# Moving attention tiles in two halves by query tile, one more group by moves, and a reordered head

### Which function is being tuned?

```python
mod = (silu(c) @ wmod).reshape(1, 6, 1, -1)
sa, ca, ga, sb, cb, gb = (mod[:, i] for i in range(6))
ga = (2 * (ga >= 0) - 1) * maximum(abs(ga), 0.25)      # gb alike
h = layernorm(x) * (1 + ca) + sa
qkv = einsum('bse,ehd->bshd', h, w_qkv)                # 16 heads, D = 64
probs = softmax(where(tril, q @ k.T / sqrt(64), -big))
x = x + ga * einsum('bqhd,hde->bqe', probs @ v, w_out)
h = layernorm(x) * (1 + cb) + sb
expert = argmax(h @ Wr.T + br)
x = x + gb * (relu(h @ W1[expert].T + b1[expert]) @ W2[expert].T + b2[expert])
```

### Which lines change?

Three things change. (1) A move is made in two halves, one for each query tile u of the group: `staged` and `turned_far` get an outer index u, each half is issued when its two shuffles are done, by both queues, and the shuffle of a half waits only for the same half of the move before. In a half the tiles of one partition lie side by side, so that one row of a DMA is far(g) x 64 numbers, not far(g) pieces of 128. (2) Group 3 is added to the groups with moves, with four of its eight tiles; some constants of the scheduler change. (3) In the head, the small vector c is loaded first and the weights wmod last; TensorE makes the two modulation columns that h needs first, then turns the first tokens, and makes the other columns later; VectorE reads those two columns out after the first four normalised tiles; and the projection of the first pair waits for the part of hT that it reads.

```diff
@@ -21,17 +21,17 @@
 CHUNKS = 4
 PT_SLOTS = 5
 STAGED = 5
-FAR = {4: 4, 5: 5, 6: 5, 7: 5}
+FAR = {3: 4, 4: 4, 5: 5, 6: 5, 7: 5}
 FAR_BUFS = 2
 ISSUE = 650.0
-LAND = 4000.0
-PV_BATCH = 4
-SCORE_LEAD = 1.4
-SCORE_TILES = 16.0
-TAKE_ACT = -800.0
-TAKE_DVE = 600.0
-ADD_DVE = 1000.0
-PROJ_LEAD = 2.5
+LAND = 4200.0
+PV_BATCH = 8
+SCORE_LEAD = 1.5
+SCORE_TILES = 24.0
+TAKE_ACT = -1500.0
+TAKE_DVE = 900.0
+ADD_DVE = 0.0
+PROJ_LEAD = 2
 NE = 8
 SMALLS_AT = 60000.0
 W_LAND = 9500.0
...
@@ -194,7 +194,7 @@
             return max(self.turned_at(key), at("value", p, key[2] // 4), free)
         if kind == "shuffle":
             m = self.move_no[p, g]
-            return max(at("exp", *key), self.move_at(m - 1)[1] if m else 0.0)
+            return max(at("exp", *key), self.move_at(m - 1, key[2] // 2)[1] if m else 0.0)
         if kind == "out":
             return max(at("norm", p, g), self.ring_free())
         if kind == "back":
@@ -250,25 +250,25 @@
         free = self.at("norm", before // CHUNKS, before % CHUNKS) if before >= 0 else 0.0
         return max(self.at("sum", p, g) + PUT, free)
 
-    def move_at(self, m):
-
-        if m not in self.moved:
+    def move_at(self, m, u):
+
+        if (m, u) not in self.moved:
             p, g = self.moves[m]
-            begin = max(self.at("shuffle", p, g, r) for r in range(4))
+            begin = max(self.at("shuffle", p, g, 2 * u + r) for r in range(2))
             if m >= FAR_BUFS:
                 q, f = self.moves[m - FAR_BUFS]
                 begin = max(begin, self.at("pv", q, f, far(f) - 1))
-            if m:
-                begin = max(begin, self.move_at(m - 1)[0] + 8 * ISSUE)
+            if u or m:
+                begin = max(begin, self.move_at(m if u else m - 1, 1 - u)[0] + 8 * ISSUE)
             if begin >= NEVER:
                 return NEVER, NEVER
-            self.moved[m] = begin + HOP, begin + HOP + 8 * ISSUE + LAND
-        return self.moved[m]
+            self.moved[m, u] = begin + HOP, begin + HOP + 8 * ISSUE + LAND
+        return self.moved[m, u]
 
     def turned_at(self, key):
 
         p, g, j = key
-        return self.move_at(self.move_no[p, g])[1] if j < far(g) else self.at("take", *key)
+        return self.move_at(self.move_no[p, g], 1)[1] if j < far(g) else self.at("take", *key)
 
     def part_of(self, p, g):
 
...
@@ -456,8 +457,8 @@
         w_pair = sb("w_pair", [P, 2, 3, 2 * D])
         wo_pair = sb("wo_pair", [P, 2, E])
         probs = [sb("probs0", [P, 4, S - QG]), sb("probs1", [P, 4, S])]
-        staged = sb("staged", [P, STAGED, P // SQUARE, 4 * SQUARE])
-        turned_far = sb("turned_far", [P, FAR_BUFS, STAGED, P // SQUARE, 4 * SQUARE])
+        staged = sb("staged", [P, 2, P // SQUARE, STAGED, 2 * SQUARE])
+        turned_far = sb("turned_far", [P, FAR_BUFS, 2, P // SQUARE, STAGED, 2 * SQUARE])
         pT = sb("pT", [P, PT_SLOTS, BANK])
         rinv_b = sb("rinv_b", [P, 2, BANK])
         oT = sb("oT", [P, 2, BANK])
...
@@ -637,15 +640,15 @@
 
         def move_blocks(queue, key, landed):
 
-            p, g, a = key
+            p, g, u, a = key
             m = plan.move_no[p, g]
-            queue.wait_ge(shuffled, 4 * m + 4)
+            queue.wait_ge(shuffled, 4 * m + 2 * u + 2)
             if m >= FAR_BUFS:
                 q, f = plan.moves[m - FAR_BUFS]
                 queue.wait_ge(pv_done, plan.order[q, f, far(f) - 1] + 1)
             for b in range(P // SQUARE):
-                queue.dma_start(turned_far[b * SQUARE:(b + 1) * SQUARE, m % FAR_BUFS, 0:far(g), a, :],
-                                staged[a * SQUARE:(a + 1) * SQUARE, 0:far(g), b, :]).then_inc(landed[m % 2], 16)
+                queue.dma_start(turned_far[b * SQUARE:(b + 1) * SQUARE, m % FAR_BUFS, u, a, 0:far(g), :],
+                                staged[a * SQUARE:(a + 1) * SQUARE, u, b, 0:far(g), :]).then_inc(landed[u], 16)
 
         block = ctx.enter_context(nc.Block())
 
@@ -659,12 +662,11 @@
             def load_out(pair):
                 sp.dma_start(wo_pair[:, pair % 2, :], w_out_pairs[pair]).then_inc(wo_in[pair % 2], 16)
 
+            sp.dma_start(c_col[:], c_in.rearrange("a e -> e a")).then_inc(c_in_sb, 16)
             for c in range(NC):
                 sp.dma_start(x_sb[:, TPC * c:TPC * c + TPC, 0:E],
                              x_tiles[:, TPC * c:TPC * c + TPC, :]).then_inc(x_in[c], 16)
-                if c == 0:
-                    sp.dma_start(c_col[:], c_in.rearrange("a e -> e a")).then_inc(mod_in, 16)
-                    sp.dma_start(wmod_sb, wmod).then_inc(mod_in, 16)
+            sp.dma_start(wmod_sb, wmod).then_inc(mod_in, 16)
             load_pair(0)
             load_out(0)
             sp.dma_start(b1_rows[:], b1.rearrange("e (f p) -> (e f) p", p=P)).then_inc(small_in, 16)
...
@@ -837,31 +839,39 @@
         @block.tensor
         def _(pe):
 
+            def mod_columns(columns):
+                for j in columns:
+                    m = pe.matmul(ps_o[:, j:j + 1], wmod_sb[:, E * j:E * j + E], c_silu[:], start=True, stop=True)
+                return m
+
+            def turn_tokens(c):
+                pe.wait_ge(norm_ready, c + 1)
+                if c >= 2:
+                    pe.wait_ge(h_ready, c - 1)
+                for t in range(TPC):
+                    m = pe.transpose(ps_two[:, c % 2, P * t:P * t + P], x_normed[:, TPC * c + t, :], ident[:])
+                m.then_inc(turn_full, 1)
+
             pe.wait_ge(silu_done, 1)
-            for j in range(6):
-                pe.matmul(ps_o[:, j:j + 1], wmod_sb[:, E * j:E * j + E], c_silu[:], start=True, stop=True)
+            pe.wait_ge(mod_in, 16)
+            mod_columns((0, 1)).then_inc(mod_full, 1)
+            pe.wait_ge(ident_made, 5)
+            turn_tokens(0)
+            turn_tokens(1)
+            mod_columns((2, 3, 4, 5))
 
             pe.matmul(ps_o[:, E:2 * E], c_silu[:].to_broadcast([P, P]), wmod_sb[:, 5 * E:6 * E],
                       start=True, stop=True).then_inc(mod_full, 1)
-
-            def turn_tokens(base, tiles):
-                for c in range(NC):
-                    pe.wait_ge(norm_ready, base + c + 1)
-                    if c >= 2:
-                        pe.wait_ge(h_ready, base + c - 1)
-                    for t in range(TPC):
-                        m = pe.transpose(ps_two[:, c % 2, P * t:P * t + P], tiles[:, TPC * c + t, :], ident[:])
-                    m.then_inc(turn_full, 1)
-
-            pe.wait_ge(ident_made, 5)
-            turn_tokens(0, x_normed)
-            pe.wait_ge(h_ready, NC)
+            turn_tokens(2)
+            turn_tokens(3)
             for s in plan.pe:
                 p, g = s.key[0], s.key[1]
                 if s.kind == "proj":
                     c, j = s.key[1], s.key[2]
                     if c == 0 and j == 0:
                         pe.wait_ge(w_in[p % 2], 48 * (p // 2) + 48)
+                    if p == 0 and j == 0:
+                        pe.wait_ge(h_ready, c + 1)
                     if s.use:
                         pe.wait_ge(bank_free[s.bank], s.use)
                     if j < 2:
@@ -891,6 +901,8 @@
                     m.then_inc(bank_full[s.bank], 1)
                 elif s.kind == "turn":
                     j, n = s.key[2], plan.number[s.key]
+                    if n == 0:
+                        pe.wait_ge(h_ready, NC)
                     if j == far(g):
 
                         pe.wait_ge(exp_done, 4 * (p * GROUPS + g) + 4)
@@ -914,10 +926,12 @@
                     u0 = 0 if j <= 2 * g else 1
                     o_half = QG * (g % 2)
                     if j < far(g):
+                        m_no = plan.move_no[p, g]
                         if j == 0:
-                            for landed in (moved, moved_soft):
-                                pe.wait_ge(landed[plan.move_no[p, g] % 2], 128 * (plan.move_no[p, g] // 2) + 128)
-                        of_head = turned_far[:, plan.move_no[p, g] % FAR_BUFS, j, :, :].rearrange("p a (u h i) -> p h u a i", u=2, h=2)
+                            for u in range(2):
+                                pe.wait_ge(moved[u], 128 * m_no + 128)
+                                pe.wait_ge(moved_soft[u], 128 * m_no + 128)
+                        of_head = turned_far[:, m_no % FAR_BUFS, :, :, j, :].rearrange("p u a (h i) -> p h u a i", h=2)
                     else:
                         n = plan.number[s.key]
                         pe.wait_ge(turn_taken[n % TURN_BANKS], n // TURN_BANKS + 1)
...
@@ -1173,11 +1187,6 @@
                 dve.wait_ge(dve_chain, chained[0])
 
             dve.memset(br_row[:], 0.0).then_inc(br_cleared, 1)
-            dve.wait_ge(c_exp_done, 1)
-            link(dve.tensor_scalar(c_den[:], c_exp[:], 1.0, None, ALU.add))
-            link(dve.reciprocal(c_rec[:], c_den[:]))
-            dve.tensor_tensor(c_silu[:], c_rec[:], c_col[:], ALU.mult).then_inc(silu_done, 1)
-
             def take_stats(tiles, loads=None):
                 for t in tiles:
```

(53 more changed lines are left out.)

### What did one profiled run look like?

One profiled execution on the slowest core, in us unless ns is written; L12 is line 12 of the kernel. 1 busy time (PEld: TensorE's weight loads), 2 busy tenths in 40 slices (PEclk: granted clock), 3 DMA queues, 4 the chain that ended last, 5 costly groups with the idle time before them and its releaser, 6 DMA issues.

```text
span 999.1 us, 19063 instructions
## 1 busy us (share of the span) xinstructions
PE 931.2 (93%) x6243; PEld 678.9 (68%) x6243; DVE 758.2 (76%) x2413; ACT 639.7 (64%) x1170; POOL 253.9 (25%) x381
## 2 busy tenths in 40 slices
PE   3999999999999999999999999999999989979795
PEld 2676666776676667666766667766776666757795
DVE  4888858886788858885888588876888598883463
ACT  2876567765785657766766577665866665634473
POOL 0213222132121411322113221231132301216353
PEclk9999999999999999999999999999999999988798
DMA  3004530263024420543027302441052202356120
GB/s 80 12 12 117 105 78 9 73 145 75 21 51 108 100 51 15 127 92 78 12 70 154 77 9 73 108 90 39 21 121 60 70 6 54 66 147 182 44 62 16
DMA packets 110275, 70.63 MB, mean 71 GB/s; under 512 B 20647, under 2 KB 103379, under 8 KB 110178
## 3 DMA queue, kind: packets, MB, share of 16 engines
q1 hardware_dynamic: 97666, 47.35, 20.0%
q0 software_dynamic: 12512, 22.07, 9.4%
HBM read 18.21 MB, written 11.77 MB: 30 GB/s over the span
## 4 chain that ended last, share of the span: by engine, by line
PE 70%; DVE 15%; ACT 6%; issue 4%; DMA 2%; SPq 2%; DVEq 0%; POOLq 0%; POOL 0%; ACTq 0%
PE ps L926 21%; PE ps L889 18%; PE ps L900 16%; PE ps L868 4%; DVE probs L1270 4%; ACT probs L1115 3%; PE ps L939 2%; PE ps L1050 2%; PE ps L872 2%; DVE probs L1273 2%; DVE staged L1286 2%; PE ps L1061 2%; DVE k_both L1249 2%; DMA turned_far<-staged 2%; SPq L647 2%
## 5 line engine op out<-in xcount | busy, mean ns | idle before, releaser
L1115 ACT ACTIVATE probs<-probs,neg_max 128x128 f32<-128x128 f32 (+15 forms) x256 | 308.6, 1207 | 99.6 <-DVE neg_max L1277 96.6
L889 PE MATMUL ps<-k_both,q_both 128*128 128x512 f32 (+2 forms) x1280 | 352.2, 397 | 9.7 <-DVE accT L1333 3.9
L1123 ACT COPY pT<-ps 128x512 f32<-128x512 f32 (+1 forms) x353 | 184.3, 557 | 153.0 <-PE ps L900 150.0
L1270 DVE TENSOR_SCALAR_CACHE_REDUCE probs<-ps 128x512 f32<-128x512 f32 (+1 forms) x384 | 248.1, 666 | 32.9 <-PE ps L889 23.0
L889 PEld LDWEIGHTS ps<-k_both,q_both 128*128 128x128 f32 x1280 | 204.0, 190 | 76.8 <-issue 33.2
L647 POOL DMA_DIRECT2D turned_far<-staged x256 | 143.7, 570 | 396.9 <-DVE staged L1286 392.0
L900 PE MATMUL ps<-ident,probs 128*128 128x128 f32 x1568 | 222.7, 277 | 4.3 <-ACT probs L1115 3.2
L900 PEld LDWEIGHTS ps<-ident,probs 128*128 128x128 f32 x1568 | 186.1, 142 | 52.3 <-issue 18.7
L926 PE MATMUL ps<-pT,v_sb 128*64 128x256 f32 (+1 forms) x1696 | 197.8, 371 | 3.9 <-ACT pT L1123 3.8
L926 PEld LDWEIGHTS ps<-pT,v_sb 128*64 128x64 f32 x1696 | 109.3, 136 | 83.5 <-issue 23.3
L793 POOL CAST k_both<-k_both 64x1024 fp32r<-64x1024 f32 x64 | 66.4, 1037 | 299.3 <-DVE k_both L1249 297.2
(11 more groups left out here) (146 smaller groups left out, 704.9 us busy)
## 6 DMA issues: line engine op xcount, KB each, us to landing
turned_far<-staged SPq DMA_DIRECT2D x192, 80.0 KB, 4.2
turned_far<-staged POOLq DMA_DIRECT2D x192, 80.0 KB, 4.0
x_sorted<-blank SPq DMA_DIRECT2D x19, 458.5 KB, 5.3
rinv_b<-spread_rows SPq DMA_DIRECT2D x128, 64.0 KB, 2.7
spread_rows<-rinv_rows SPq DMA_DIRECT2D x256, 0.5 KB
turned_far<-staged POOLq DMA_DIRECT2D x64, 64.0 KB, 2.5
turned_far<-staged SPq DMA_DIRECT2D x64, 64.0 KB, 2.5
probs<-in_L_ffn_W_dram SPq DMA_DIRECT2D x1, 2048.0 KB, 8.1
```

The lines of the kernel that those rows point to most:

```text
L889: m = pe.matmul(ps_ring[:, s.bank, 0:w], q_split[r % 2][:, q0:q0 + P], k_split[r % 2][:, part, k0:k0 + w], start=(part == 0), stop=(part = ...
L1115: act.activation(row, row, ACT.Exp, bias=neg_max[:, g, r:r + 1], accum_out=row_sum[:, g, r:r + 1]).then_inc(exp_done, 1)
L1123: act.copy(pT[:, n % PT_SLOTS, lo:BANK], ps_turn[:, n % TURN_BANKS, lo:BANK]).then_inc(turn_taken[n % TURN_BANKS], 1)
L1270: dve.tensor_scalar(row, ps_ring[:, bank, 0:w], 1.0, LOWEST, ALU.mult, ALU.max, accum_out=highest).then_inc(bank_free[bank], 1)
```

### What were the times without the change?

| | before |
|---|---|
| time, median of 3 (lowest to highest) | 999.62 us (997.9 to 999.8) |
| profiled execution: time, span | 1000.88 us, 999.1 us |
| TensorE busy (mean granted clock) | 931.2 us, 93% (0.978) |
| VectorE busy | 758.2 us, 76% |
| ScalarE busy | 639.7 us, 64% |
| GpSimd busy | 253.9 us, 25% |
| bytes moved by DMA | 70.63 MB |

### What was expected?

TensorE was taken to bound the attention part, busy 98% from 400 to 500 us. From 999.6 us, minus 18 (transposes), 1 (switches) and 5 (head), plus 2 (queues), gave 977.6, rounded down to 977 us; range 966 to 992.

### Faster or slower?

Change in run time: -1.7%.

The changed kernel takes 981.99 us (median of 9 runs, 977.38 to 988.99) beside 999.07 us before; the ratio is 0.9834, with a 95% interval of 0.9807 to 0.9862. The profiled execution took 981.04 us and spans 979.3 us.

What follows compares the result with a forecast made beforehand.

Steps and rivals of the forecast that it cites:

- The head: Before the first projection: needing four normalised tiles first lets it start about 6 us earlier, counted as 5 us saved.
- The transposes: On TensorE in attention: group 3 gives up 128 of 1568 transposes at 0.142 us each, so 18.2 us leave TensorE.
- The constants: On TensorE: larger batches should save a little on switches between kinds of work, counted as 1 us.
- The queues: On both issuing queues: 640 issues instead of 256 fit, but doublings and row sums may wait behind them, 2 us.
- The strongest way to slower: 384 extra issues per queue delay doublings and row sums 5 us in every pair, giving 1017 us; chance of slower 0.07.

### Why the total was right and the sum was not

The prediction said 977 us, from 999.6, and the kernel takes 982.0 us. The head's term was right and that of the transposes had the right size; the terms of the constants and of the queues were far off, in opposite directions, and nearly cancelled. That they did is luck.

**Main cause.** The kernel is 17 us faster because three parts of the change gain 48 us and the fourth gives 30 us back. In steps, each measured on the chip: 1000.1 us before; 995.4 us with the new head; 970.3 us with the scheduler's new constants as well; 951.8 us with group 3 by whole moves as well; 982.0 us once the moves are made in halves. (The steps add up to 18.1 us; beside its own runs of the kernel before, at 999.1 us, the changed kernel gained 17.1.)

**The transposes: the right size, not shown to be the right way.** Taking 128 of 1568 transposes off TensorE was forecast to save 18.2 us of its work, at 0.142 us each. With whole moves it saved 18.5 us (970.3 to 951.8), and VectorE had room for the square transposes that replace them, as was said: it is at 79% of the span there. But between the profiled executions of the kernels without and with group 3 by whole moves (spans 966.6 and 955.0 us) TensorE's busy time fell by 1.1 us only, from 909.3 to 908.2, and its idle time by 10.5. The transposes' own row fell from 225.1 to 202.5 us; against it, the values matmuls came in 113 unbroken sequences and not in 84, which at some 0.30 us each (the estimate under the constants, below) takes 9 us back. Why the idle time fell is open, and the closeness of 18.2 and 18.5 is in part luck. The profiled execution with whole moves was also the slowest of its five, 956.7 us beside 951.2 to 952.0.

**The head: right.** Forecast 5 us, measured 4.7 us (995.4 us with the head alone). The first score matmul came 5.5 us earlier, at 27.8 us, not at 33.3.

**The constants: mis-sized, 1 us against 25 us.** The prediction named fewer switches between kinds of matmul, and put 1 us on them without counting. The constants alone took the kernel from 995.4 to 970.3 us. The same matmuls were done with 19.6 us less of TensorE's busy time, and the unbroken sequences of values matmuls fell from 135 to 84. A sequence costs some 0.30 us for going in and coming out, an estimate from the starts of neighbouring matmuls; 51 fewer make 15 of the 19.6 us. That is as far as the mechanism is shown. In the changed kernel the new constants are worth 24.7 us as well (1006.7 to 982.0), but there the sequences are 110 and 106, TensorE's busy time differs by 1.1 us, and the gain is idle time; what makes it is open. A profile of an engine at 98% looks as if only removed work could help; but a busy engine also pays when one kind of matmul gives way to another, and that could have been read from the timeline: 0.202 us from a transpose to a values matmul, where the next transpose comes after 0.109.

**The queues: mis-sized, 2 us against 30 us.** The prediction counted 640 issues on each queue instead of 256, priced them at GpSimd's 0.57 us (37% of the span), held them against a group of over 10 us, and concluded that they fit, with 2 us for what waits behind them. At that price they do fit, 16 x 0.57 = 9.1 us. The step that failed is the count for SyncE, which was the late queue: its issues cost more, and its row sums were left out of the sum. An issue on SyncE takes 0.63 us from start to start (12 in 7.53 us), and SyncE also puts the row sums of every group and gets them back (1.5 and 1.3 us). For one group in halves that is 16 x 0.63 + 2.8 = 12.9 us. Group 3 is 8 of the 72 key tiles of a pair of about 105 us, 11.7 us by this estimate: its own moves don't fit into its own time. With whole moves it is 8 x 0.65 + 2.8 = 8.0 us, and they fit.

The trace shows more than the estimate. In the pair that begins its moves at 371.5 us, SyncE issued without a pause for 33 us and spent 13.7, 14.3 and 15.5 us on groups 3, 4 and 5, while the first halves of groups 3 to 6 became ready 10.9, 12.2 and 15.0 us apart. So it began group 4 late by 3 us, and groups 5 and 6 by 5 us each. It issued the last of a group 8 to 10 us after the group's last shuffle, and GpSimd, with as many issues, mostly 4 us after it. TensorE waited 23.3 us, in 12 pieces, for moves to land, and none of the 12 is for group 3's own: five are for group 4, six for group 5 and one for group 7 of the last pair. The moves that were added came in time, and the ones behind them paid.

The proof is a kernel in which only the share changed: one of SyncE's two strips of every second half went to GpSimd, so that SyncE issued 480 and GpSimd 800. With all work of the other engines in the same order it took 950.0 us, 32.0 us less, and TensorE waited 6.3 us for moves. Now a group needs 12 x 0.63 + 2.8 = 10.4 us of SyncE (an estimate, as before), which is again below 11.7. The Trainium skill's page "DMA: Bandwidth & Descriptors" says under "Rules for kernel authors" that spreading DMAs over several issuing engines gives no bandwidth and only saves the sequencer's issue time, and that many small transfers are to be made one large one. On the first the runs agree as far as they go: with the same bytes, handing over issues brought 32.0 us; bandwidth was not tried. On the second they agree with five groups by moves, where undoing the halves (40 KB back to 80 KB) brought 30.2 us, and not with four, where halves were 8.6 us faster.

**Why 17 us of waits cost 32.** Between the two profiled executions, which differ by 30.2 us, TensorE's idle time differs by 18.9 us, 17.0 of them waits for moves, and its busy time by 11.3. At the end of each of the five longest of the 12 waits, or within 0.8 us after it, TensorE was granted 1.2 GHz and not 2.4. From 300 to 325 us the granted clock was 0.93 in the changed kernel and 1.00 with more issues on GpSimd, with 111 and 177 matmuls done. Over the span the mean granted clock was 0.976 and 0.984. That is 47 and 30 us at the lower level (twice the missing share of 979.3 and 949.1 us), so some 8 us of work lost (an estimate), of the 11.3 us by which busy time differs; the other 3 are open. The Trainium skill's page "TensorE: Matmul & The Clock Gate", section "Part 1: The HAM clock gate", says that this gate on the clock has two states, half and full, and none between; the means below 1 are then shares of time, and the trace agrees, with no level but 0.5 and 1.0 in its records.

**The interaction.** Halves are not bad in themselves. With four groups by moves and the new constants they gained 8.6 us (970.3 us whole, 961.7 us in halves). With five groups they lose 30.2 us. Seen the other way, group 3 gains 18.5 us with whole moves and costs 20.3 us with halves. Why halves gain for four groups was not looked into further.

**The strongest way to slower.** The prediction gave 1017 us, by doublings (GpSimd's copies of the keys to the other half of the partitions) and row sums delayed by 5 us in every pair. A loss near that size was real, 4 us a pair (32.0 us over eight), but it came by moves that landed late; TensorE's waits in the changed kernel show none for a doubling. And the constants hid it. With the old constants in the changed kernel it shows: 1006.7 us, slower than before. The chance of 0.07 for slower was too small for a sum in which the largest loss was waved through.

### What carries over to other kernels?

Hold the work of an issuing queue against the shortest stage that needs it, not against the span: issues per group, times the time from one issue to the next, plus all else that the queue carries. When a transfer is cut into halves, its issues double, and if a queue gets late, the first remedy is to hand a few issues to the queue that has room. Take the price of an issue from the queue in question, and look for the harm in the stages behind the short one. When a change also moves the preferences of a scheduler, measure these alone: here they were the largest gain, 25 us, and they hid a loss of 30.

### What did the runs show of the hardware?

- An issue of 32 rows from SBUF to SBUF took GpSimd 497 ns if each row was one piece of 1280 or 1024 bytes (changed kernel), and 570 ns if it was four or five pieces of 512 bytes (kernel before; means). SyncE took 591 and 610 ns (medians): half the bytes in a fifth or a quarter of the pieces made an issue hardly cheaper there.
- Half the bytes landed in 2.0 us (40 KB in pieces of 1280 bytes, on SyncE in the changed kernel; 2.4 us with more issues on GpSimd), the whole in 3.5 us (80 KB in pieces of 512 bytes, on SyncE with whole moves; 4.2 us in the kernel before).
- On TensorE, a values matmul (64 columns of the array) started 0.202 us after a transpose, and a score matmul 0.309 us after a values matmul, where a transpose follows a transpose after 0.109 us and a values matmul its like after 0.102 us on average (new head alone, 200 to 800 us; medians but for the last).
